# Projection by channel block, a second bank for weighted values, an earlier first score step and unread products, at the end of a state-space and cross-attention layer

**Profiler page.** How to read it: one execution, slowest core, us unless ns; L and a number is a source line. 1 busy time by engine, 2 the same in 40 slices (tenths; PEclk the granted TensorE clock), 3 DMA queues, 4 the chain that set the end, 5 groups by cost and what they waited for, 6 DMA issues and landing times.

```text
span 2425.4 us, 33657 instructions
## 1 busy us (share of the span) xinstructions
PE 2075.0 (86%) x12304; PEld 1275.0 (53%) x12304; DVE 1743.5 (72%) x2584; ACT 1053.9 (43%) x1646; POOL 338.5 (14%) x364
## 2 busy tenths in 40 slices
PE   5999999999999999884659787988698888749997
PEld 3666666666666666541224344444344445626665
DVE  6677777777777778769999999989999994120000
ACT  1222222222222222337675867586758861312221
POOL 1111111111111111100000100100010000344222
PEclk8999999999999999997879888988899986659999
DMA  6000000000000100011111111111001103113441
GB/s 237 1 1 18 27 26 1 18 27 26 1 18 13 46 1 1 1 39 58 52 41 36 42 35 42 37 41 35 35 19 59 53 18 109 43 35 94 117 115 17
DMA packets 62428, 99.24 MB, mean 41 GB/s; under 512 B 13268, under 2 KB 45039, under 8 KB 61776
## 3 DMA queue, kind: packets, MB, share of 16 engines
q1 hardware_dynamic: 55120, 90.10, 11.2%
q0 software_dynamic: 7168, 7.32, 1.7%
HBM read 83.01 MB, written 15.53 MB: 41 GB/s over the span
## 4 chain that ended last, share of the span: by engine, by line
PE 52%; DVE 32%; issue 10%; ACT 4%; POOL 1%; DMA 1%; DVEq 0%; ACTq 0%; POOLq 0%; SPq 0%
PE po L1728 9%; PE pa L1718 9%; DVE arena L1493 8%; PE pa L2258 5%; PE po L2267 5%; PE pa L1676 4%; DVE arena L1483 4%; PE pt L1693 3%; PE pa L1998 2%; DVE arena L1115 2%; DVE arena L1501 2%; PE pa L1708 2%; PE po L2037 2%; PE pa L1767 1%; DVE arena L1117 1%
## 5 line engine op out<-in xcount | busy, mean ns | idle before, releaser
L1998 PE MATMUL pa<-arena 128*128 128x512 f32 x512 | 298.5, 712 | 87.8 <-DVE arena L1501 87.6
L1493 DVE TENSOR_TENSOR_SCAN arena<-arena 128x1024 f32<-128x1024 f32 x128 | 292.3, 2283 | 7.9 <-ACT arena L899 7.5
L556 POOL TENSOR_SCALAR arena<-arena 128x2 f32<-128x2 f32 (+1 forms) x92 | 27.7, 301 | 1513.3 <-DVE arena L1357 836.2
L1728 PE MATMUL po<-arena 128*128 128x256 f32 x960 | 224.2, 385 | 0.0
L1998 PEld LDWEIGHTS pa<-arena 128*128 128x128 f32 x512 | 101.2, 217 | 219.0 <-DVE arena L1501 117.6
L1718 PE MATMUL pa<-arena 128*128 128x512 f32 x480 | 212.3, 594 | 3.6 <-ACT arena L719 3.3
L1185 DVE TENSOR_TENSOR arena<-pa,arena 128x512 f32<-128x512 f32 x256 | 158.5, 681 | 68.2 <-PE pa L1676 68.2
L741 ACT COPY arena<-pa 128x512 f32<-128x512 f32 x128 | 65.7, 600 | 325.3 <-PE pa L1676 325.3
L883 ACT ACTIVATE arena<-arena 128x510 f32<-128x510 f32 x256 | 170.5, 717 | 59.5 <-DVE arena L1493 51.3
L1728 PEld LDWEIGHTS po<-arena 128*128 128x128 f32 x960 | 176.7, 189 | 32.9 <-issue 6.0
L1621 DVE TENSOR_TENSOR arena<-po,arena 128x512 f32<-128x512 f32 x16 | 11.1, 692 | 236.9 <-PE po L2267 236.9
(11 more groups left out here) (247 smaller groups left out, 3739.6 us busy)
## 6 DMA issues: line engine op xcount, KB each, us to landing
arena<-bc_rows SPq DMA_DIRECT2D x64, 512.0 KB, 4.3
arena<-in_L_ffn_W SPq DMA_DIRECT2D x16, 1024.0 KB, 8.0
arena<-in_L_attn_W SPq DMA_DIRECT2D x8, 1024.0 KB, 5.6
rows_to_experts<-arena SPq DMA_DIRECT2D x4, 1024.0 KB, 12.7
arena<-rows_to_experts SPq DMA_DIRECT2D x8, 512.0 KB, 9.7
out<-arena SPq DMA_DIRECT2D x5, 512.0 KB, 8.9
arena<-in_x SPq DMA_DIRECT2D x4, 512.0 KB, 5.9
arena<-in_rows SPq DMA_DIRECT2D x8, 256.0 KB, 3.1
```

The source lines that it names most:

```text
L1493: v.tensor_tensor_scan(h.rearrange(flat), decay.rearrange(flat), h.rearrange(flat), 0.0, ALU.mult, ALU.add).then_inc(scan_done, 1)
L1728: last = mm(po[s][:, ts(i, D)], gT[:, c, ts(tile, P)], w2[:, c, :], start=c == 0, stop=c == FM - 1)
L1998: last = mm(pa[c][:, :], ident, uh[i % len(uh)][:, n, :], start=g == 0 and n == 0, stop=g == NS // NG - 1 and n == NG - 1)
```

**Starting point.**

| | us |
|---|---|
| median of 3 runs | 2439.77 (2437.06 to 2440.63) |
| profiled execution, its own time | 2427.17 |
| its span in the trace | 2425.4 |
| TensorE (PE) busy | 2075.0 (86%) |
| VectorE (DVE) busy | 1743.5 (72%) |
| ScalarE (ACT) busy | 1053.9 (43%) |

**Computes.**

```python
def _L1_attn_ref(...):
    ...
    y = jnp.einsum('bldn,bln->bld', h, Cc)
    y = y + x * D
    y = y * jax.nn.silu(z)
    return y @ out_proj_w.T + out_proj_b          # 512 channels -> 256
def _L1_xattn_ref(x, context, Wq, Wk, Wv, Wo, bo):  # 8 heads of 64
    ...
    attn = jax.nn.softmax(scores, axis=-1)
    out = jnp.einsum('bhij,bhjd->bhid', attn, v)
    out = out.transpose(0, 2, 1, 3).reshape(B, Sq, h * d)
    return out @ Wo + bo
def _L1_ffn_ref(x, Wr, br, W1, b1, W2, b2):        # 8 experts, top 2, capacity 512
    logits = xf @ Wr + br
    topv, topi = jax.lax.top_k(logits, K)
    rank = jnp.cumsum(sel, axis=0) - sel
    ...
x = x + _L1_attn_ref(_layernorm(x), ...)
x = x + _L1_xattn_ref(_layernorm(x), ctx_768, ...)
x = x + _L1_ffn_ref(_layernorm(x), ...)
```

**Patch.** In the stage without a head, the projection goes channel block by channel block (block outermost, each behind its own `yg_ready`), into pa0 and pt0, ahead of the end of the previous pair's cross attention; ScalarE copies the last values ahead of its end too. In the lone stage, weighted values alternate between po1 and pa1, and weighting a tile waits for the normalisation of the tile before the previous one. The first lone score step goes ahead of the last query projection; the logits of the pair before are kept by VectorE after the first step's maximum, and TensorE no longer waits for them there. The ranks' totals move from pa1 into pa0. Products that nobody reads are put at three places: 7 before the last pair's normalised rows, 1 and 6 at the end of the lone stage.

```diff
     def cross_banks(p, n):
         if p is None and n is None:
-            return CrossBanks(True, lone_score, lone_tr, (lone_out, lone_out))
+            return CrossBanks(True, lone_score, lone_tr, (lone_out, lone_out), (bank_av, pa[1]))
...
# ScalarE
+            if p is not None and n is None:
+                last_out(len(LAST_SLOTS) - 1)
             if crossing:
                 cross(UNITS + 3)
...
             if p is not None:
-                if n is None:
-                    last_out(len(LAST_SLOTS) - 1)
...
# VectorE
+        def logits_kept(pair):
+            dve.wait_ge(route_done, pair + 1)
+            v.tensor_tensor(lgall[:, ts(pair, TT), :], route_bank[...], r_r..., ALU.add).then_inc(logits_ready, 1)
         def early_routing(i):
             if i == 0:
+                logits_kept(PAIRS - 2)
                 dve.wait_ge(logits_ready, PAIRS - 1)
                 compared(0, NT - TT)
...
-                    v.tensor_tensor(at2..., bank_av[:, :]...
+                    v.tensor_tensor(at2..., at.av[tile % 2][:, :]...
...
-            if q is not None:
-                dve.wait_ge(route_done, q + 1)
-                v.tensor_tensor(lgall[:, ts(q, TT), :], route_bank[...], wide(r_r, TT), ALU.add).then_inc(logits_ready, 1)
+            if q is not None and (n is not None or p is None):
+                logits_kept(q)
...
# TensorE
+        def kept_busy(bank, count):
+            for _ in range(count):
+                mm(bank[:, :], ident, last_kT[:, 0, :], start=True, stop=True)
...
-                if u % 4 == 0 and tile:
-                    pe.wait_ge(at2_ready, 4 * q + tile)
+                if u % 4 == 0 and tile > ahead:
+                    pe.wait_ge(at2_ready, 4 * q + tile - ahead)
...
+                if at.lone and i == 10:
+                    pe.wait_ge(logits_ready, q)
...
+            if p is not None and n is None:
+                for c in range(IC):
+                    pe.wait_ge(yg_ready, IC * p + c + 1)
+                    if c == 0:
+                        pe.wait_ge(v2_out, TT * p + TT)
+                    for s in range(2):
+                        for i in range(2):
+                            last = mm(last_proj_banks[s][:, ts(i, D)], dtx[:, c, ts(2 * s + i, P)], w_out[:, c, :], start=c == 0 and i == 0, stop=c == IC - 1,
+                                      skip_group_check=True)
+                        if c == IC - 1:
+                            last.then_inc(proj_done, 1)
+            if at.lone:
+                pe.wait_ge(at2_ready, 4 * q + TT - 1)
+                kept_busy(po[1], 1)
             if q is not None:
                 cross(UNITS + 1)
                 cross(UNITS + 2)
-            if p is not None:
+            if p is not None and n is not None:
                 pe.wait_ge(yg_ready, IC * p + IC)
-                if n is not None:
-                    pe.wait_ge(in_out, 8 * n + 1)
-                else:
-                    pe.wait_ge(v2_out, TT * p + TT)
+                pe.wait_ge(in_out, 8 * n + 1)
                 for s in range(2):
...
                 for i in range(UNITS + 3, UNITS + 4 + 2 * ahead):
                     cross(i)
+            if at.lone:
+                pe.wait_ge(at2_ready, 4 * q + TT)
+                kept_busy(po[1], 6)
+            if p is not None and n is None:
+                pe.wait_ge(late_out, late_base + QC)
+                kept_busy(pa[1], 7)
...
                 for m in range(4):
+                    if n is None and m == 3:
+                        pe.wait_ge(late_out, late_base + LATE - 2)
+                        scores2(0, lone_score, last_kT)
                     queries(m)
-                if n is None:
-                    pe.wait_ge(late_out, late_base + LATE - 2)
-                    scores2(0, lone_score, last_kT)
...
-                if q is not None:
+                if q is not None and n is not None:
                     pe.wait_ge(logits_ready, q + 1)
```

More of the change, by code:

```diff
@@ L178, with __init__ @@
 class CrossBanks:
-    def __init__(self, lone, score, tr, out):
-        self.lone, self.score, self.tr, self.rows, self.out = lone, score, tr, out[0], out[1]
+    def __init__(self, lone, score, tr, out, av):
+        self.lone, self.score, self.tr, self.rows, self.out, self.av = lone, score, tr, out[0], out[1], av
 class Arena:
@@ L351, in decoder @@
     x_banks, z_banks = (pt[0], pa[0], pa[1], pa[2]), (pa[0], pa[2], pt[0], pt[1])
-    proj_banks, xp_bank = (pa[3], pt[0]), pa[1]
+    proj_banks, last_proj_banks, xp_bank = (pa[3], pt[0]), (pa[0], pt[0]), pa[1]
     def cross_banks(p, n):
         if p is None and n is None:
-            return CrossBanks(True, lone_score, lone_tr, (lone_out, lone_out))
-        return CrossBanks(False, (bank_score, bank_score), (bank_tr, bank_tr), (bank_tr, bank_score))
+            return CrossBanks(True, lone_score, lone_tr, (lone_out, lone_out), (bank_av, pa[1]))
+        return CrossBanks(False, (bank_score, bank_score), (bank_tr, bank_tr), (bank_tr, bank_score), (bank_av, bank_av))
     value_banks, route_banks, route_bank = (po[1], po[1], po[0], po[0]), (pa[2], pa[3]), pa[2]
@@ L1286, in ranked @@
             dve.wait_ge(rank_done, ready)
-            total = pa[1][:, 0:NT * NE].rearrange("p (t e) -> p t e", t=NT)
+            total = pa[0][:, NT * NE:2 * NT * NE].rearrange("p (t e) -> p t e", t=NT)
             if first == 0:
@@ L1314, in weighed @@
             v.tensor_tensor(gate[1][:, at], gate[0][:, at], gexp[:, at], ALU.mult).then_inc(tags_ready, 1)
+        def logits_kept(pair):
+            dve.wait_ge(route_done, pair + 1)
+            v.tensor_tensor(lgall[:, ts(pair, TT), :], route_bank[:, 0:TT * NE].rearrange("p (t e) -> p t e", t=TT),
+                            r_r.unsqueeze(1).broadcast_to([P, TT, NE]), ALU.add).then_inc(logits_ready, 1)
         def early_routing(i):
             if i == 0:
+                logits_kept(PAIRS - 2)
                 dve.wait_ge(logits_ready, PAIRS - 1)
@@ L1465, in cross @@
                     step.after(v.reciprocal(sm[:, tile, :], sm[:, tile, :]))
-                    v.tensor_tensor(at2.rearrange("p (h d) -> p h d", h=QH), bank_av[:, :].rearrange("p (h d) -> p h d", h=QH),
+                    v.tensor_tensor(at2.rearrange("p (h d) -> p h d", h=QH), at.av[tile % 2][:, :].rearrange("p (h d) -> p h d", h=QH),
                                     sm[:, tile, :].unsqueeze(2).broadcast_to([P, QH, QD]), ALU.mult).then_inc(at2_ready, 1)
@@ L1566, in mixer @@
                     dve.wait_ge(proj_done, 2 * p + s + 1)
-                    v.tensor_tensor(half, proj_banks[s][:, :].rearrange("p (t d) -> p t d", t=2), half, ALU.add).then_inc(proj_added, 1)
+                    v.tensor_tensor(half, (proj_banks if n is not None else last_proj_banks)[s][:, :].rearrange("p (t d) -> p t d", t=2), half, ALU.add).then_inc(proj_added, 1)
                 dve.wait_ge(proj_added, 2 * p + 2)
@@ L1589, in mixer @@
                 step_sizes()
-            if q is not None:
-                dve.wait_ge(route_done, q + 1)
-                v.tensor_tensor(lgall[:, ts(q, TT), :], route_bank[:, 0:TT * NE].rearrange("p (t e) -> p t e", t=TT), wide(r_r, TT), ALU.add)\
-                    .then_inc(logits_ready, 1)
+            if q is not None and (n is not None or p is None):
+                logits_kept(q)
             want = (HEAD_STEPS - (HEAD_ALONE if first else 0) if n is not None else 0) + (TAIL_STEPS if p is not None else 0) + (CROSS_STEPS if q is not None else 0)
@@ L1886, in ranks @@
             mm(pa[0][:, at], strict, flat_sel[:, at], start=True, stop=True)
-            mm(pa[1][:, at], ones, flat_sel[:, at], start=True, stop=True).then_inc(rank_done, 1)
+            mm(pa[0][:, NT * NE + first * NE:NT * NE + end * NE], ones, flat_sel[:, at], start=True, stop=True).then_inc(rank_done, 1)
+        def kept_busy(bank, count):
+            for _ in range(count):
+                mm(bank[:, :], ident, last_kT[:, 0, :], start=True, stop=True)
         def mixer(p, q, n, head_alone=False):
@@ L2032, in weigh2 @@
                     pe.wait_ge(v2_out, TT * q + 2)
-                if u % 4 == 0 and tile:
-                    pe.wait_ge(at2_ready, 4 * q + tile)
+                if u % 4 == 0 and tile > ahead:
+                    pe.wait_ge(at2_ready, 4 * q + tile - ahead)
                 for b in range(2):
                     for k in range(2):
-                        last = mm(bank_av[:, ts(h0 + 2 * b, QD)], pT[u % 2][:, 2 * b + k, :],
+                        last = mm(at.av[tile % 2][:, ts(h0 + 2 * b, QD)], pT[u % 2][:, 2 * b + k, :],
                                   (last_vv if at.lone else vv)[:, 2 * (tile // 2) + k, ts(h0 + 2 * b, QD)], start=k == 0, stop=k == 1)
```

**Forecast.** The prediction took one serial chain near the end, from scan to experts, as the bound. Projection 10, queries 2, first score step 1 and last router 1.5 sum to 14.5 us off 2439.8: 2425.3 us, 2418 to 2432 eight times in ten.

**Effect.** Run time stayed within half a per cent, down by 0.43%.

| | before | changed |
|---|---|---|
| median of 20 runs, us | 2442.72 (2437.06 to 2448.13) | 2431.03 (2426.71 to 2441.86) |
| ratio, 95% interval | | 0.9957 (0.9947 to 0.9967) |
| profiled execution's own time / span, us | 2427.17 / 2425.4 | 2434.47 / 2432.7 |

The changed kernel is faster by 0.43%, which is 10.5 us (8.1 to 12.9; the two medians lie 11.7 us apart); 14.5 us were forecast. Yet its profiled execution is longer than the one of before. Two things are in those traces: everything up to the experts got shorter, and the first expert got longer.

The account below looks back on a forecast made before the run.

Parts of the forecast that it names:

- The projection's term: Last pair's projection, by blocks: three quarters fits between the gating operations, VectorE's add can start at about 2000; 10 us.
- The serial chain sets the end: Near the program's end, scan finish to experts: one serial chain; what shortens it moves everything behind it; sum 14.5 us.
- The queries at the full clock, 2 us: First half of the queries, 6.12 us against 3.60 for the second: filling the pause ahead removes most of 2.5 us.
- the 3 us feared: Rows' transposes, ahead of the queries: the fill, if it runs at half clock, may delay them by up to 3 us.
- The products, 3.5 us in all in the sum: Unread products before the rows and ending the lone stage: full clock for queries, 2 us, and last router, 1.5 us.
- The slower case: Fills delay the rows, shifted pauses leave lone tiles and experts' start at half clock: about 2446 us; slower 0.02.
- The first score step, 1 us: Start of the lone stage: first score step, maximum and exponential no longer stand behind router and logits; 1 us.
- The second bank, nothing: Lone stage's weighted values: no gain, since the tile's first weighting waits for ScalarE's copy of transposed weights, not the normalisation.
- The products at the end, 1.5 us: Last router, 3.58 us at half clock: six products ahead may bring full clock; 1.5 us as even chance of 3.

**Why the direction held and the size did not.**

The forecast was 14.5 us faster, 2425.3 us in 2418 to 2432. Measured were 10.5 us (8.1 to 12.9) and a median of 2431.03. The gain needs two parts of the change together. One is the earlier projection: with its old place put back alone the kernel took 2439.27 us, 8.2 more (6.8 by the ratios to the kernel before). The other is the seven unread products before the last pair's rows. With all unread products left out the kernel took 2445.07 us, no less than before, though the projection was as early. With only these seven left out, and a scatter of tags by GpSimd left out as well, which stalls the first expert in typical executions, it took 2419.21, against 2418.47 for the kernel before and 2410.32 for the changed one without that scatter. The two effects do not add: 8.2 and 14.0 us stand against 10.5 together. In the traces the stage behind both is what differs: its first three tiles took 59.8 us with the old place of the projection, 63.6 in the changed kernel and 70.6 without the unread products.

Two steps failed. The projection's term was too large by about 2 us, and the sum put the lone tiles' clock at nothing and so priced the unread products at 3.5 us, where leaving them out cost 14.0. The first explains about half of the 4 us that are missing from the forecast. The second does not explain the rest, as the changed kernel has these products; that rest stays open.

- *The serial chain sets the end: held.* Without the scatter of the tags, whose stalls come and go, the traces of the two kernels give, term by term from the end of VectorE's last gating operation on the scan to the experts: 7.5 us to the add of the projection to the rows, 2.0 from there to the first router, 0.7 to the first weighting, -0.6 in the lone stage, 2.5 from its last output product to the logits, nothing from there to the first expert. Their sum, 12.1, is one execution against one; the medians of these two kernels differ by 8.2. In these executions about 2 us were lost ahead of the last gating, which the changed one reached at 1998.3 and the other at 1996.3. That can be chance: the eight traces of kernels with the change reach it between 1994.2 and 1999.8. The other 2 us are not settled.
- *The projection, 10 us: mis-sized.* The add moved 8.0 us, from 13.4 us after the gating to 5.4, and 7.5 in the two traces without the scatter. I had three quarters of the products fitting between the gating operations, and the add at about 2000. But a row of 16 products was only one of two banks; 32 products need 7.1 us even at the full clock (1997.31 to 2004.4). TensorE was with the other pair's attention until 1997.3, though the first block was ready at 1995.65, and so the gating hides only the first of four blocks. The add follows at 2005.2.
- *The queries at the full clock, 2 us: held.* From the last gating to the first router it is 25.5 us with the products before the rows and 28.1 without them, 2.6 us. They delay the transposes behind them by 0.8 us (13.6 us after the gating against 12.8), not by the 3 us feared.
- *The products, 3.5 us in all in the sum: the step that failed in its mechanism.* The sum had a term for the queries and one for the last router, and none for the lone tiles, as if their clock were given. It is not: the first three take between 59.7 us (granted clock 0.73) and 70.6 us (0.55), for the same products. TensorE's granted clock has two levels here, 1.2 and 2.4 GHz, and these tiles alternate between them (0.50 from 2076 to 2084 us of the changed kernel, 1.00 from 2089 to 2105), pausing up to 2.65 us for ScalarE's copies in between. The page "TensorE: Matmul & The Clock Gate" of the Trainium skill, section "HAM oscillation — how this bites in real kernels", describes a kernel whose clock falls again at every wait for DMA between its bursts of products. The trace agrees in part: the clock falls and rises here too, but not with every pause. Behind the same pause of 1.85 us ahead of the third tile the weighting ran at half clock in the changed kernel (1.97 us) and at the full one in the kernel with the products before the rows alone (1.10 us). The stage's beginning matters: held back by 4.3 us, a kernel without the products before the rows took 2411.97 us instead of 2419.21, though the pause ahead of the stage grew with the delay. It does not settle the pattern: with the same code and the same beginning these tiles took 59.8 us in one trace and 63.6 in two.
- *The slower case: half of its mechanism was real.* It had the products delay the rows and the lone tiles at half clock eat all of the gain, at 2446 us. The lone tiles did just that in the kernel without the unread products, 0.55 of the clock and 2445.07 us. But there the products were missing, and where they stand they delay the rows by only 0.8 us, so that the two times are so close is luck. It belonged into the sum, as the price of not filling the pause.
- *The first score step, 1 us: nearly.* The first router to the first weighting takes 7.5 us instead of 8.2. VectorE's second maximum starts 5.1 us behind the start of the router instead of 5.7, since the comparisons of the routing still stand ahead of it.
- *The second bank, nothing: as the traces have it.* The step from the first tile to the second is 22.53 us in both, and the pause ahead of the third is 1.85 us in both, ended by ScalarE's copy. It was not tried alone.
- *The products at the end, 1.5 us: none measurable.* From the end of the last output product to VectorE's add of the logits it is 10.8 us instead of 13.2, but a kernel with the products before the rows alone took 2408.32 us against 2410.32 with all of them (both without the tags' scatter). In the trace without the end products the first three lone tiles were 3.8 us quicker, which hides part of what was lost behind them: the experts began 155.3 us after the gating against 153.4.

**What to carry to other kernels.**

When a step on the serial chain is moved forward, look at the clock of the stage that follows, in the windows view, and not only at where the chain now stands: 8 us were won ahead and 7 lost behind until the pause between was filled. A stage that pauses often can be several us faster or slower for what stands ahead of it (11 us here), and by some us from one execution to the next (3.8 here), so a change of a few us ahead of it is judged by undoing it alone over many runs, not by one trace. Count the products of a step over all its banks before saying how much of it hides under something else.

**What the runs showed of the hardware.**

With a scatter by GpSimd left out (32 transfers of 8 bytes for each of 128 rows, beside the first expert) the kernel before was 23.9 us faster and the changed one 20.7, by their medians. While the scatter ran and just behind it, ScalarE's gelus started up to 24 us later than the products that they wait for had ended by the profile (the fifth block by 2170.3, its gelu at 2194.3), and the up projection went on only as a gelu ended. Three traces with the scatter show this, with 273.9 to 276.3 us from the first expert to the end; the profiled execution of before had the same scatter, no such delay and 254.4 us, and the six traces without the scatter have 252.5 to 253.3. What delays the wait is not shown.

A busy TensorE is not one at the full clock. At the beginning of the lone stage of the kernel before it is busy 17.0 of 18 us with narrow products and stays at half clock, in the windows view:

```profile
2039.00:2057.00 18.00, 16.99 (x59) 12.84 (x58) 9.73 (x35) 6.42 (x21) 0.00 (x0) 0.50 0.00 0
```

In the same kernel, once the clock is up, the same scores take 1.13 us instead of 2.07. From 1990 to 2171 us, the last two stages and the routing, its granted clock is 0.65 on average, and the lowest of its forty slices shows 5 tenths, where 6 was said above.
